# A graph network block on one core: the four edge passes written out instead of looped

### Which function is being tuned?

```python
def gat_layer(x, W, a_l, a_r, b, src, dst, num_nodes):   # twice: 2 heads, then 1
    z = (x @ W).reshape(num_nodes, heads, d)
    el = jnp.einsum('nhd,hd->nh', z, a_l)
    er = jnp.einsum('nhd,hd->nh', z, a_r)
    e = el[src] + er[dst]
    e = jnp.where(e > 0, e, NEG_SLOPE * e)
    m = jax.ops.segment_max(e, dst, num_segments=num_nodes)
    ex = jnp.exp(e - m[dst])
    s = jax.ops.segment_sum(ex, dst, num_segments=num_nodes)
    alpha = ex / s[dst]
    msg = z[src] * alpha[:, :, None]
    return jax.ops.segment_sum(msg, dst, num_segments=num_nodes) + b[None, :, :]
...
def _gin_conv(x, src, dst, n, W1, b1, gamma, beta, W2, b2):   # twice
    agg = jax.ops.segment_sum(x[src], dst, num_segments=n)
    h = x + agg
    h = jax.nn.relu(_batchnorm(h @ W1 + b1, gamma, beta))
    return jax.nn.relu(h @ W2 + b2)
```

### Which lines change?

All five engine programs of an edge pass call `in_order`, which writes out every group with a constant group number, in place of `unrolled`. Waits on the group number thereby become waits on constants, and addresses that came from the loop counter become fixed; the register loads of the node block addresses stay, and so does the order of work. The other stages keep their loops.

```diff
+def in_order(total, unroll, body):
+
+    for s in range(total):
+        body(s, s % unroll, s // unroll)
...
-            unrolled(pool, NG, RING, slot, 4, 2)
+            in_order(NG, RING, slot)
...
-                unrolled(sp, NG, RING, slot, 4, 2)
+                in_order(NG, RING, slot)
...
-            unrolled(dve, SLOTS, RING, slot, 4, 4)
+            in_order(SLOTS, RING, slot)
...
-            unrolled(pe, SLOTS, RING, slot, 4, 4)
+            in_order(SLOTS, RING, slot)
...
-            unrolled(act, SLOTS if attend else NG, RING, slot, 8, 4)
+            in_order(SLOTS if attend else NG, RING, slot)
```

### Where does the old version spend its time?

The page is one execution under the profiler, slowest core; times in us unless marked ns, Lnnn a source line. Parts: engine busy times, 40 slices in busy tenths (PEclk is TensorE's granted clock), DMA queues, the critical chain, the costliest instruction groups (busy, mean ns, idle before and its releaser), DMA issues. The chain is left out here.

```text
span 7506.3 us, 86034 instructions
## 1 busy us (share of the span) xinstructions
PE 4150.2 (55%) x18333; PEld 2761.1 (37%) x18333; DVE 3876.8 (52%) x10890; ACT 2164.0 (29%) x6875; POOL 3679.3 (49%) x3694
## 2 busy tenths in 40 slices
PE   2555555555564555555555974555555755555558
PEld 1344444444443333333332462222222522222236
DVE  5555555655564555555556763444434444344346
ACT  0455555555533334333432220000000400000004
POOL 1344444444415445444442206666766166666651
PEclk8666677777786777777777986766666866677679
DMA  2222222222213333333332033333333133332222
GB/s 68 84 76 75 78 77 78 78 78 78 78 60 92 84 84 85 85 86 85 85 86 73 6 105 87 86 87 86 90 89 87 62 87 89 87 87 86 86 74 71
DMA packets 285595, 601.88 MB, mean 80 GB/s; under 512 B 70343, under 2 KB 143621, under 8 KB 285526
## 3 DMA queue, kind: packets, MB, share of 16 engines
q0 software_dynamic: 169408, 465.22, 22.9%
q1 hardware_dynamic: 106038, 126.74, 5.3%
q10 hardware_dynamic: 10080, 9.18, 0.4%
HBM read 554.68 MB, written 46.19 MB: 80 GB/s over the span
## 5 line engine op out<-in xcount | busy, mean ns | idle before, releaser
L842 POOL DMA_INDIRECT work<-rows_gat,idx_ring x1760 | 1748.3, 993 | 2089.1 <-ACT arena L1116 1298.9
L842 POOL DMA_INDIRECT work<-rows_gin,idx_ring x1760 | 1771.8, 1007 | 1227.2 <-issue 1012.9
L1044 PE MATMUL psum<-work,hot 128*128 128x256 f32 x3520 | 1400.9, 518 | 1295.5 <-issue 836.3
L1044 PE MATMUL psum<-arena,hot 128*128 128x258 f32 (+1 forms) x3520 | 1284.6, 501 | 1369.2 <-DVE arena L904 1270.7
L904 DVE SCALAR_TENSOR_TENSOR arena<-arena,step_same,psum 128x256 f32 x1760 | 845.1, 480 | 1575.3 <-remote 544.8
L1044 PEld LDWEIGHTS psum<-work,hot 128*128 128x128 f32 x3520 | 730.1, 240 | 1966.3 <-issue 1419.2
L1044 PEld LDWEIGHTS psum<-arena,hot 128*128 128x128 f32 x3520 | 779.9, 246 | 1677.9 <-DVE arena L904 845.3
L904 DVE SCALAR_TENSOR_TENSOR arena<-arena,psum 128x129 f32 (+1 forms) x2640 | 955.5, 390 | 845.9 <-remote 610.7
L1093 ACT ACTIVATE arena<-hot,arena 128x128 f32<-128x128 f32 x2640 | 793.3, 387 | 412.6 <-issue 382.0
L1116 ACT ACTIVATE arena<-work,arena 128x129 f32<-128x129 f32 (+1 forms) x2640 | 891.9, 425 | 11.1
L1082 ACT COPY idx_ring<-step_idx 128x8 int32 (+1 forms) x444 | 84.7, 193 | 2597.3 <-DMA work<-rows_gin,idx_ring 2494.5
(11 more groups left out here) (236 smaller groups left out, 3301.3 us busy)
## 6 DMA issues: line engine op xcount, KB each, us to landing
arena<-dl_rows SPq DMA_DIRECT2D x220, 256.0 KB
work<-rows_gat,idx_ring POOLq DMA_INDIRECT x1760
work<-rows_gin,idx_ring POOLq DMA_INDIRECT x1760
rows_gat<-work SPq DMA_DIRECT2D x49, 130.0 KB, 1.8
rows_gat<-work SPq DMA_DIRECT2D x49, 129.0 KB, 2.1
x_rows<-arena ACTq DMA_DIRECT2D x49, 128.0 KB, 2.2
work<-x_rows SPq DMA_DIRECT2D x49, 128.0 KB, 2.1
x_rows<-arena SPq DMA_DIRECT2D x49, 128.0 KB, 1.9
```

The lines of the kernel that those rows point to most:

```text
L842: nc.gpsimd.indirect_dma_start(ring[:, c, j], None, table, bass.IndirectOffsetOnAxis(ap=idx_ring[:, c, j:j + 1], axis=0)).then_inc(rows_in ...
L1044: nc.tensor.matmul(sums(j), pick[:, (c - 2) % RING, j], rhs, start=True, stop=True)\
```

### How long did it take before?

| | before |
|---|---|
| time without a profile, median of 3 | 5861.25 us (5856.53 to 5864.81) |
| span of the profiled execution | 7506.3 us |
| instructions in the profile | 86034 |
| busy: PE, DVE, ACT, POOL | 4150.2, 3876.8, 2164.0, 3679.3 us |
| gathers' queue | 169408 packets, 465.22 MB, 22.9% of 16 engines |
| instruction queues | 69 packets, 0.75 MB |

### What was expected?

GpSimd's gather queue and a ring of four row buffers were taken to set the pace. 5861 us less 45 (attention passes) and 120 (plain passes) gave about 5696, rounded to 5700 us; range 5460 to 5930 us in 8 of 10 cases.

### Faster or slower?

The edit hardly moved the run time (+0.38%).

The kernel with the passes written out takes 5885.27 us (median of 14, 5874.44 to 5907.63), against 5863.51 us (median of 14) for the kernel before: a ratio of 1.0038, 95% interval 1.0028 to 1.0047, so about 22 us slower.

The account below looks back on a forecast made before the run.

Parts of the forecast that it names:

- 485 us of idle time: Two plain passes: gather idle time, 2.2 us a group, left unexplained by 1760 times 0.30 us out of 1012.9 us.
- a quarter of it, 120 us: Two plain passes: share of the unexplained idle time counted as gain, since much of it was likely recording.
- 0.2 us a group gained, 45 us: Two attention passes: small gain expected from writing out the loops, over 220 groups.
- a wait of 5.9 us for ScalarE: Second pass: GpSimd waits for ScalarE's weighting to free a buffer, groups 15.6 us apart, so loop turns show nothing.
- The way to a slower time: Plain passes: engine short of instructions, 220 groups at 13.49 us, adds 280 us, 6140 us; slower by over 0.2%: 0.26.

### Why was the prediction wrong?

It forecast 5700 us, 161 us faster; the time rose by 0.38%, about 22 us. The direction was wrong, and the range (5460 to 5930 us) held the time only because it was wide.

**The step that failed was to take idle time of the profiled execution for cost of the loops.** The argument was: the gathers of the two plain passes, which only gather rows and sum them, show 485 us of idle time, 2.2 us a group, that nothing visible explains; loop turns, counter arithmetic and computed waits are candidates, and the change removes them. In the timed kernel there was nothing of that kind to remove. The profiled execution had taken 7506.3 us, the timed ones 5863.5 us. Five kernels that keep every loop of the plain passes, profiled at 5860 to 5885 us, run each of these passes in 1125 to 1126 us, which is 880 gathers at 1.25 us and 25 us more; written out, the passes take 1126 and 1130 us. In the long profiled execution they had taken 1313 and 1312 us. With the plain passes alone written out the ratio was 1.0008 (0.9999 to 1.0016). The prediction said that much of the gap was likely recording and then counted a quarter of it, 120 us; the right share was none.

**The attention passes.** These two passes also weight the rows, on ScalarE. The forecast was 0.2 us a group gained, 45 us, beside a wait of 5.9 us for ScalarE at every group. That wait, too, was not seen in profiles of normal length: looped, the second pass goes on after 0.31 us. The passes were held by GpSimd's gathers (1100 us of the second pass's 1133.5 us looped, at 1.25 us each), and in the two-head pass by VectorE and ScalarE as well, busy for 94% of it. Sparing loop turns had nothing to shorten there; with the attention passes alone written out the ratio was 1.0025 (1.0012 to 1.0038).

**The way to a slower time.** The rival was an engine short of instructions in the plain passes, at 280 us. To think of the instructions was right: their queues moved 389 packets instead of 69. The passes and the size were wrong. No run shows an engine short of instructions; what the runs show beside TensorE's packets is rows that landed late. The plain passes hardly noticed: they took 1126 and 1130 us, not 280 us more.

**Main cause of the measured outcome: TensorE's written-out program in the two attention passes.** With it alone written out the kernel was slower by 0.36% (0.23 to 0.49), the whole loss. Its profiled execution had lost 16 us in the two-head pass and 7 us in the one-head pass against a kernel run beside it with TensorE looped. It had 86 more instruction packets of 16 KB. In the two-head pass nine groups had such a packet begin within 0.75 us after their last gather's end, and their rows came 2.65 to 3.24 us after it instead of 1.8 us, 10 us together. In each of the nine VectorE (0.7 to 2.5 us), ScalarE (0.2 to 2.0 us) and TensorE (0.4 to 3.4 us) waited in turn, in a pass with little slack. The rest of the 16 us and the 7 us are not explained. With TensorE in a loop of twelve groups, with 36 packets of 16 KB against 22 with four groups, the ratio was 1.0005 (0.9996 to 1.0013). The link from packet to late landing is their coincidence: nine of nine here, 15 of 15 over the four kernels with TensorE written out in this pass, none in the loops. Two runs that were to bring the packets without the straight code (idle instructions on SyncE, and the loop of twelve groups) brought hardly any, so packets and straight code are not separated.

The costs do not add: with VectorE's and ScalarE's programs written out instead, 0.11% (0.01 to 0.20) was lost without late rows, at a granted clock of 0.90 against 0.95 in the two-head pass. In the full change that pass had a clock of 0.88 and took 1196.9 us against 1163.2 us looped, in an execution 18 us above the median; late rows make 7 of these 34 us, and the groups with over 1 us at half clock rose from 30 to 61 of 97. So in the full change more of this pass's loss goes with the lower clock than with late rows. What starts the additional stretches at half clock is open, and so is how the 22 us are shared between the two.

### What carries over to other kernels?

Compare the profiled span with the timed one before reading a wait as a cost: if they differ by 28%, only what the timed execution must also contain may enter a sum. Here the gathers' own pitch already said how little the loops had to give: four passes of 880 times 1.25 us and the 1329 us outside them in the trace of before make 5729 us, so at most 132 us of the 5861 us could go, and the forecast had 165 us. Writing out a long loop was not free here: the instruction queues moved 389 packets instead of 69, 352 of them while rows were gathered, and the time rose by 0.38%. The program that cost most, TensorE's (0.36% with 108 packets of 16 KB), lost nothing certain when its loop was merely made three times as long (ratio 1.0005, 0.9996 to 1.0013, with 36).

### What did the runs show of the hardware?

- TensorE's loop body of twelve groups, some 121 recorded TensorE instructions each in the two-head pass, turned there without any instruction packet from 505 us to the pass's end at 1411 us; with the program written out, queue q8 moved 86 packets of 16 KB more than with the loop of four groups, one about every 22 us (median) in that pass.
- The instruction packets that came with TensorE's program (q8) were of 16 KB and took 0.9 to 1.7 us; those on the other instruction queue (q14) were of 8 KB, with a median of 0.4 us. All 15 of 16 KB that began within 1 us after a group's last gather in the two-head pass went with rows 0.5 to 1.6 us late. With 88 packets of 8 KB and TensorE looped, no group of that pass landed over 1.99 us; three groups in the other kernels, at 2.20 to 2.59 us, had only 8 KB ones beside them.
- Looped or not, GpSimd paused once in 96 gathers of the two-head pass for 1.4 to 1.9 us instead of 0.30 us. In the loops each such pause came with some five groups of 10.6 to 11.4 us, or more, instead of 10.2 us, with TensorE partly at half of the full clock.
